# Angle preparation queued one slot later in a fused attention and FFN kernel, with a new prologue order

## The edit

- A block's angle chunks are queued at the end of slot 2 (before: slot 1). The queue is emptied, the residual loaded and the next block's norm queued at the end of slot 5 where a block has one chunk, of slot 6 where it has two (before: slot 5 always).
- In the prologue the first norm handles its two row tiles one after the other, and the first transposes run tile by tile into four PSUM banks (before: both tiles together, two banks in turn).
- The first weight chunk comes and is split as two tiles of 128 rows; the first K and Q products use a tile's high half for all eight banks before its low half.
- Wo is split later, in eight tiles whose high (ScalarE) and low (VectorE) parts are separate queue elements (before: four pairs of twice the size, from the first queue position on).
- In the prologue one step of V is moved between the two halves of the first scores.

```diff
@@ -254,6 +254,38 @@
             bfree[b] = (tl,)
             tok["xt", 0, f] = (th, tl)
             tok["xt_pe"] = t
+
+        def norm_first():
+
+            base = (LN_X, LN_O)
+            halves = [x_sb[:, 0:1024], x_sb[:, 1024:2048]]
+            r0 = ln_rstd(base[0], 1, ln_stats(halves[0], base[0], 0, [tok["x", 0]]))
+            t1 = ln_stats(halves[1], base[1], 0, [tok["x", 1]])
+            tok["xn", 0] = (ln_apply(halves[0], halves[0], base[0], 0, r0),)
+            r1 = ln_rstd(base[1], 1, t1)
+            tok["xn", 1] = (ln_apply(halves[1], halves[1], base[1], 0, r1),)
+
+        def xt_first():
+
+            dsth, dstl = xts[0]
+            done = [None] * 4
+            for tt in range(2):
+                pe.wait(*tok["xn", tt], t_const)
+                for kc in range(KC):
+                    f, o = kc // 2, (kc % 2) * 256 + tt * 128
+                    done[f] = pe.inc(lambda e, f=f, o=o, kc=kc, tt=tt: e.transpose(
+                        bank[4 + f][:, o:o + 128],
+                        x_sb[:, tt * 1024 + kc * 128:tt * 1024 + (kc + 1) * 128], eye[:]))
+            for f in range(4):
+                dh, dl = dsth[:, f * 512:(f + 1) * 512], dstl[:, f * 512:(f + 1) * 512]
+                ac.wait(done[f])
+                th = ac.inc(lambda e, f=f, dh=dh: e.activation(dh, bank[4 + f][:], AF.Copy))
+                dv.wait(th)
+                tl = dv.inc(lambda e, f=f, dh=dh, dl=dl: e.scalar_tensor_tensor(
+                    dl, bank[4 + f][:], 1.0, dh, op0=ALU.mult, op1=ALU.subtract))
+                bfree[4 + f] = (tl,)
+                tok["xt", 0, f] = (th, tl)
+            tok["xt_pe"] = done[3]
 
         def xt_rows(par, waits):
 
@@ -532,6 +564,26 @@
             sp.wait(*waits)
             tok["wl", which, c] = sp.dma(ctr, stage.rearrange("p (a d) -> p a d", d=D), src)
 
+        def tile_load(which, kc, stage, ctr):
+
+            src = w_d[which][kc * 128:(kc + 1) * 128, :]
+            tok["wl", which, kc // 2] = tok["wlt", kc] = sp.dma(ctr, stage, src)
+
+        def tile_hi(which, kc, stage, waits=()):
+            dh = wreg[which][:, kc * 1024:(kc + 1) * 1024]
+            ac.wait(*waits)
+            th = ac.inc(lambda e: e.activation(dh, stage, AF.Copy))
+            tok["wh", which, kc // 2] = tok["wth", which, kc] = th
+
+        def tile_lo(which, kc, stage):
+            dh = wreg[which][:, kc * 1024:(kc + 1) * 1024]
+            dl = wreg[which][:, 8192 + kc * 1024:8192 + (kc + 1) * 1024]
+            th = tok["wth", which, kc]
+            dv.wait(th)
+            tl = dv.inc(lambda e: e.scalar_tensor_tensor(
+                dl, stage, 1.0, dh, op0=ALU.mult, op1=ALU.subtract))
+            tok["wt2", which, kc] = tok["wc", which, kc // 2] = tok["w", which] = (th, tl)
+
         def weight_hi(which, c, stage, waits=()):
             dh = wreg[which][:, c * 2048:(c + 1) * 2048]
             ac.wait(tok["wl", which, c], *waits)
@@ -553,16 +605,18 @@
         def first_kq(which):
 
             t = [None] * 8
-            for c in range(4):
-                pe.wait(*tok["wc", which, c], *tok["xt", 0, c])
-                for m in range(8):
-                    if c == 0:
-                        pe.wait(*bfree[m])
-                    for kc in (2 * c, 2 * c + 1):
-                        xh = xth[:, kc * 256:(kc + 1) * 256]
-                        xl = xtl[:, kc * 256:(kc + 1) * 256]
-                        for i, (a, r) in enumerate(three(wh(which, kc, m * 128, 128),
-                                                         wl(which, kc, m * 128, 128), xh, xl)):
+            for kc in range(KC):
+                th, tl = tok.get(("wt2", which, kc), tok["wc", which, kc // 2])
+                xh = xth[:, kc * 256:(kc + 1) * 256]
+                xl = xtl[:, kc * 256:(kc + 1) * 256]
+                for lows in range(2):
+                    pe.wait(*((tl,) if lows else (th, *tok["xt", 0, kc // 2])))
+                    for m in range(8):
+                        if kc == 0 and lows == 0:
+                            pe.wait(*bfree[m])
+                        terms = three(wh(which, kc, m * 128, 128), wl(which, kc, m * 128, 128), xh, xl)
+                        for i in ((2,) if lows else (0, 1)):
+                            a, r = terms[i]
                             f = lambda e, m=m, a=a, r=r, s=(kc == 0 and i == 0), z=(kc == 7 and i == 2): \
                                 e.matmul(bank[m][:, 0:256], a, r, start=s, stop=z)
                             if kc == 7 and i == 2:
@@ -991,16 +1045,18 @@
         f32o, f32w = wreg[3][:].bitcast(F32), wreg[2][:].bitcast(F32)
         st_a = [(f32o[:, i * 2048:(i + 1) * 2048], c_w[i]) for i in range(4)]
         st_b = [(f32w[:, i * 2048:(i + 1) * 2048], c_wb[i]) for i in range(4)]
-        for c in range(4):
+        tiles0 = [st_a[0][0][:, i * 1024:(i + 1) * 1024] for i in range(2)]
+        for kc, ctr in ((0, c_w[0]), (1, c_w[5])):
+            tile_load(0, kc, tiles0[kc], ctr)
+        for c in range(1, 4):
             weight_load(0, c, *st_a[c])
         for c in range(4):
             weight_load(1, c, *st_b[c])
-        weight_hi(0, 0, st_a[0][0])
-        for f in ln_x(False):
-            f()
-        weight_lo(0, 0, st_a[0][0])
-        for f in range(4):
-            xt_fill(f, ())
+        norm_first()
+        xt_first()
+        for kc in range(2):
+            tile_hi(0, kc, tiles0[kc], [tok["wlt", kc]])
+            tile_lo(0, kc, tiles0[kc])
         load_x(x_d, 1, [tok["xt_pe"]])
         for c in range(4):
             if c > 0:
@@ -1022,19 +1078,30 @@
         steps = v_steps(0, 0)
         run(steps, 2)
         scores(0, 0, 0)
+        run(steps, 1)
         scores(0, 0, 1)
-        run(steps, 2)
+        run(steps, 1)
         later = []
 
-        def wo_pair(c):
-            weight_pair(3, c, st_o[c % 2][0], [x for i in range(4) for x in tok["wc", 2, i]])
-            tok["wo_hi"], tok["wo_stage"] = tok["w", 3]
-
-        later += [lambda: wo_pair(0), lambda: wo_pair(1)]
+        def wo_tile(kc, low):
+            c, h = kc // 2, kc % 2
+            stage = st_o[c % 2][0][:, h * 1024:(h + 1) * 1024]
+            if low:
+                tile_lo(3, kc, stage)
+                tok["wo_hi"], tok["wo_stage"] = tok["w", 3]
+            else:
+                tile_hi(3, kc, stage, [tok["wl", 3, c], *(x for i in range(4) for x in tok["wc", 2, i])])
+
+        def wo_parts(k0):
+            return ([lambda: wo_tile(k0, False)]
+                    + [lambda k=k: (wo_tile(k, True), wo_tile(k + 1, False)) for k in range(k0, k0 + 3)]
+                    + [lambda: wo_tile(k0 + 3, True)])
+
+        later += [lambda: None] * 5 + wo_parts(0)
         later += [lambda c=c: weight_load(3, c, *st_o[c % 2], tok["wc", 3, c - 2]) for c in (2, 3)]
-        later += [lambda: None, lambda: wo_pair(2), lambda: wo_pair(3)]
-
-        pend = []
+        later += [lambda: None] * 4 + wo_parts(4)
+
+        pend, done = [], 5
         for g in range(NB):
             last = g == NB - 1
             for s in range(HP):
@@ -1107,14 +1174,16 @@
                         load_x(x2_d, 0, [*gone, tok["x2"]])
                     elif NB > 1:
                         load_x(x2_d, 1, [*gone, tok["x2"]])
-                if s == 1 and g > 0:
-                    for i in range((g - 1) * 16 // (NB - 2), min(g * 16 // (NB - 2), 16)):
+                if s == 2 and g > 0:
+                    chunks = range((g - 1) * 16 // (NB - 2), min(g * 16 // (NB - 2), 16))
+                    for i in chunks:
                         later += trig_chunk(i)
-                if s == 5:
+                    done = 5 if len(chunks) < 2 else 6
+                if s == done:
                     while later:
                         later.pop(0)()
                     load_res(g)
-                if s == (2 if last else 5) and NB > 1:
+                if s == (2 if last else done) and NB > 1:
                     later += ln_x()
                 if s == 7 and g == NB - 2:
                     load_trig([tok["trig_st"], tok["kq", 0, g + 1, 7], tok["kq", 1, g + 1, 7]])
```

## The computation

```python
def attn(x, wq, wk, wv, wo):               # blocks of W = 256 rows, H = 16 heads
    q, k, v = proj(wq), proj(wk), proj(wv)  # x @ w.T, split into blocks and heads
    k2, v2 = [previous block, this block] of k and v
    scores = einsum('bhjqd,bhjkd->bhjqk', q, k2) / sqrt(64)
    scores = where(band & in_sequence, scores, neg)   # band: qi + 1 <= ki <= qi + 256
    return (softmax(scores) @ v2, heads joined) @ wo.T

def ffn(x, theta, phi, theta_noise, phi_noise):
    real = x @ cos(theta + theta_noise)
    imag = x @ sin(phi + phi_noise)
    return sqrt(real * real + imag * imag)

x = x + layernorm(attn(layernorm(x), wq, wk, wv, wo))
x = x + layernorm(ffn(layernorm(x), theta, phi, theta_noise, phi_noise))
```

## Baseline

| what | value |
|---|---|
| median of 3 runs | 2694.57 us (2693.46 to 3006.41) |
| profiled execution, its own time | 2678.75 us |
| span in the profile, slowest core | 2677.2 us (cores: 2659.3 to 2677.2) |
| TensorE matmul (PE) busy | 2554.7 us, 95% |
| VectorE (DVE) busy | 1399.7 us, 52% |
| ScalarE (ACT) busy | 973.8 us, 36% |
| GpSimd (POOL) busy | 534.2 us, 20% |
| PE on the chain of work that ended last | 83% of the span |
| granted TensorE clock, mean of a core | 0.980 to 0.984 of full speed |

### Profiler output for the unedited kernel

The page is one execution under the profiler, slowest core; times in us unless marked ns, Lnnn a source line. Parts: engine busy times, 40 slices in busy tenths (PEclk is TensorE's granted clock), DMA queues, the critical chain, the costliest instruction groups (busy, mean ns, idle before and its releaser), DMA issues.

```text
span 2677.2 us, 47088 instructions; the slowest of 8 cores (2659.3 to 2677.2 us)
## 1 busy us (share of the span) xinstructions
PE 2554.7 (95%) x16752; PEld 1547.1 (58%) x16752; DVE 1399.7 (52%) x2796; ACT 973.8 (36%) x2189; POOL 534.2 (20%) x676
## 2 busy tenths in 40 slices
PE   7899999999999998999999999999999999999998
PEld 6556565657565756565656566666654444444443
DVE  5544444444454544444545454444546466766675
ACT  4433242424242424242433333333434234433333
POOL 0112121222222222212222222121213111111111
PEclk9999999999999998999999999999999999999999
DMA  7112121212121212112121212121261655555563
GB/s 255 64 32 65 33 64 32 64 35 61 40 56 40 56 40 77 51 56 64 33 64 33 71 27 70 41 67 44 64 189 41 211 142 123 132 138 140 150 150 75
DMA packets 261654, 213.50 MB, mean 80 GB/s; under 512 B 178224, under 2 KB 227632, under 8 KB 260400
## 3 DMA queue, kind: packets, MB, share of 16 engines
q1 hardware_dynamic: 261424, 210.49, 29.0%
HBM read 117.64 MB, written 50.33 MB: 63 GB/s over the span
## 4 chain that ended last, share of the span: by engine, by line
PE 83%; DMA 5%; DVE 4%; issue 3%; POOL 2%; ACT 2%; SPq 1%; DVEq 0%; ACTq 0%; POOLq 0%
PE pb L907 19%; PE pb L292 18%; PE pb L367 13%; PE pb L333 12%; PE pb L432 7%; PE pb L509 6%; PE pb L473 5%; PE pb L703 3%; DMA r_sb<-thb 2%; PE pb L567 2%; DMA x<-r_sb 1%; POOL r_sb L394 1%; DVE stats L449 1%; SPq L59 1%; DMA r_sb<-phb 1%
## 5 line engine op out<-in xcount | busy, mean ns | idle before, releaser
L292 PE MATMUL pb<-xth,wreg 128*128 128x256 bf16 x3840 | 713.8, 278 | 0.0
L461 POOL TENSOR_SCALAR p_sb<-p_sb,stats 128x384 f32<-128x384 f32 (+2 forms) x512 | 357.2, 709 | 1377.6 <-DVE stats L457 821.1
L452 ACT ACTIVATE p_sb<-pb,stats 128x384 f32<-128x384 f32 (+2 forms) x512 | 287.4, 562 | 835.9 <-DVE stats L449 805.4
L292 PE MATMUL pb<-xtl,wreg 128*128 128x256 bf16 x1920 | 533.2, 278 | 0.0
L292 PEld LDWEIGHTS pb<-xth,wreg 128*128 128x128 bf16 x3840 | 381.6, 99 | 120.6 <-issue 70.2
L447 DVE TENSOR_TENSOR pb<-pb,mask_s 128x256 f32<-128x256 f32 (+1 forms) x512 | 209.9, 410 | 294.9 <-PE pb L432 294.7
L367 PE MATMUL pb<-wreg,aoh 128*128 128x512 bf16 x1024 | 309.8, 379 | 0.0
L333 PE MATMUL pb<-wreg,xth 128*128 128x512 bf16 x1024 | 305.0, 379 | 4.0 <-ACT q_sb L311 2.6
L432 PE MATMUL pb<-k_sb,q_sb 64*128 64x384 f32 (+2 forms) x1408 | 233.9, 433 | 74.7 <-ACT p_sb L452 74.7
L449 DVE TENSOR_REDUCE stats<-pb 128x1 f32<-128x384 f32 (+2 forms) x512 | 272.8, 533 | 54.6 <-DVE pb L447 2.3
L482 DVE COPY pt_sb<-pb 128x384 f32<-128x384 f32 (+2 forms) x256 | 135.4, 529 | 197.2 <-PE pb L473 196.9
(11 more groups left out here) (109 smaller groups left out, 3141.6 us busy)
## 6 DMA issues: line engine op xcount, KB each, us to landing
x_sb<-x SPq DMA_DIRECT2D x64, 512.0 KB, 5.3
r_sb<-x SPq DMA_DIRECT2D x32, 512.0 KB, 6.0
x<-r_sb SPq DMA_DIRECT2D x32, 512.0 KB, 2.7
wreg<-x SPq DMA_DIRECT2D x32, 512.0 KB, 7.7
y<-wreg SPq DMA_DIRECT2D x64, 256.0 KB, 2.7
trig<-o_sb SPq DMA_DIRECT2D x64, 128.0 KB, 2.0
sums<-o_sb SPq DMA_DIRECT2D x32, 256.0 KB, 3.4
wreg<-trig SPq DMA_DIRECT2D x4, 2048.0 KB, 19.8
```

The costliest lines, as they stand in the source:

```text
L292: e.matmul(bank[b][:, 0:256], a, r, start=s, stop=z)
L452: texp = ac.inc(lambda e, e2=e2, pu=pu, sc=sc: e.activation(pu, sc, AF.Exp, bias=stats[:, col + e2:col + e2 + 1], scale=1.0, accum_out=sta ...
L461: tok["p", e2, qs] = po.inc(lambda e, e2=e2, pu=pu: e.tensor_scalar(pu, pu, stats[:, col + 4 + e2:col + 5 + e2], 1.0, op0=ALU.mult, op1=AL ...
```

## On the chip

The edit saved 4.8% of the run time.

The change makes the kernel faster: the ratio of the times is 0.9522, with a 95% interval of 0.9504 to 0.9541. It takes 2564.1 us (2562.70 to 2564.35) against 2693.46 us (2689.18 to 2694.57) before; all times here are medians without those executions in which one die ran at a visibly lower clock.

The account below looks back on a forecast made before the run. TensorE was taken to bound the attention stage; 65 us idle, 40 us clock, 3.9 us transposes and 4 us Wo split sum to 113 us, less 13 us taken back, giving 2595 us, range 2568 to 2640.

Parts of the forecast that it names:

- The main cause: Attention stage: VectorE's in-order angle sum waits for its load, 96.6 us; three queue positions later, about 9 us, nearly all vanishes.
- The clock: Attention stage: after each TensorE wait the granted clock drops, losing about 3 us; over 14 blocks about 40 us.
- The idle time: Attention stage: of TensorE's 74.7 us waiting for exponentials in 17 waits, about 65 us would go.
- the 13 us taken back: Deduction: sine, splits and two table loads meet slot 4's exponentials, and Wo pieces meet slots 1 to 3 of block 0.
- what the sum was taken from: The time before, 2694.57 us, from which the 113 us, less 13 us taken back, came off to give 2595 us.
- The late split of Wo: Removes part of a stretch that loses 3.4 us idle and 1.6 us of clock, say 4 us.
- The four-bank transposes: The first transposes, on four banks, remove 3.9 us.
- The strongest way to the other side: Delayed ScalarE work makes TensorE wait as long in slot 4 as in slot 3: 2710 us; slower had chance 0.03.

## Review

### Why the prediction was right in its mechanism and too cautious in its size

**The main cause, right.** The prediction said that TensorE idles because VectorE, working in order, stands at the angle sum until its load lands, and that three queue positions are about as long as that wait. That is what the runs show. In the traces VectorE's waits for these loads fell from 96.6 to 7.5 us, TensorE's wait for the exponentials from 74.7 to 1.0 us. With the move of the angles alone the kernel took 2573.6 us against 2686.8 before; with everything but that move 2673.8; with the whole change but the sum alone put back beside its load 2681.5, no faster than before (ratio 0.9998, 0.9968 to 1.0027). A block took 131 us before (1837.0 us for 14) where the prediction reads some 125; nothing hangs on it, as the sum now starts 9.5 us behind the start of the copy in block 1, where about 9 us were estimated.

**The clock, right in kind.** About 40 us were forecast for the half clock after each idle; the same matmuls of the stage took 34.1 us less busy time (1754.6 to 1720.6). In the kernel before, each idle of 5.6 to 7.2 us in blocks 1 to 7 was followed by a stretch of 5 us or more at a granted clock of 0.50, that is 1.2 GHz; after, the grant stays at 1.00 through the same slots. The forecast took block 1 for all fourteen: the idles of 3.3 to 4.6 us in blocks 8 to 14 dropped the grant too, but in four of these blocks (8, 10, 12 and 14) it came back after about half as long. The Trainium skill, page "TensorE: Matmul & The Clock Gate", section "HAM oscillation — how this bites in real kernels", describes the same pattern, a wait for a transfer that drops the clock again for the next piece of work; the trace agrees, with its 0.50, though here it is VectorE that waits for the transfer and TensorE behind it.

**The idle time, a little low.** 65 of the 74.7 us were forecast to go, and 73.7 went.

**The step that failed: the 13 us taken back.** The prediction added up 113 us and took 13 off again: it let the sine, the splits and two table loads (1.28 us each in the traces) collide with the exponentials of the next slot while TensorE runs at full speed, and the pieces of Wo with the first slots of block 0. The sine and the exponentials do meet, but the meeting was moved, not added: in block 1 VectorE waits once 1.71 us for a pair of exponentials where it otherwise waits 0.87, in the kernel before as after. The two waits, and TensorE's waits at the product with V in the stage of the angles after:

```profile
248.60 0.17 DVE L457 RECIPROCAL stats<-stats 128x2 f32<-128x2 f32 x1 [1.71 <-ACT p_sb L452]
239.31 0.17 DVE L489 RECIPROCAL stats<-stats 128x2 f32<-128x2 f32 x1 [1.71 <-ACT p_sb L484]
PE pb L541 <- DVE pt_sb L514: 5.7, 14, 0.4
```

What reaches TensorE is 0.4 us per block, 5.7 us in all, already inside the 105.8 us that this stage gained; its idle time of all kinds fell by 71.7 us there. The stage in which Wo is split became shorter too, by 8.3 us. So the term was forecast at 13 us, and the stages show no loss for it.

Without the deduction the forecast is 113 us, and the span fell by 114.8 (2677.2 to 2562.4). That these lie so close is in part luck: 65 us of idle time were forecast and 71.7 came in the stage of the angles, 40 us of clock and 34.1 came, 4 us for Wo and 8.3 came, 3.9 us for the first transposes and 0.3 came. The misses nearly cancel.

**The second failed step: what the sum was taken from.** The rows came from an execution of 2678.75 us, and the sum was taken from 2694.57 us, which is the longest of the fifteen executions of the kernel before that count here (2668.82 to 2694.57). The wait differs from core to core, and the slowest core counts. In the profiled execution cores 0 and 1 wait 73.6 and 74.7 us for the exponentials and end after 2673.3 and 2677.2 us; the other six wait 57.3 to 59.8 us and end after 2659.3 to 2664.2 us. The row of core 3 (2660.6 us) in the waits of TensorE:

```profile
PE pb L432 <- ACT p_sb L452: 57.3, 17, 5.8
```

After the change the cores lie within 6 us (2556.4 to 2562.4), and executions within 2 us. So removing the wait also removed the spread: with the move of the angles alone the executions lie between 2572.65 and 2574.42 us, with everything but that move between 2669.06 and 2680.9. That the longer executions of the kernel before owe their time to longer waits is not shown, as only one was traced; their granted clocks fit it (slowest core at 0.978 in one of 2690.8 us, 0.982 in one of 2668.82). The 15.8 us between 2678.75 and 2694.57 stood in no row of the trace that the sum was made from. With the two steps put right, the forecast 113 us come off 2678.75, which gives 2566 us, where 2564.1 were measured; the forecast was 2595 us and its lower bound 2568 us.

**The small terms.** The late split of Wo was given 4 us; the stage in which it lies became 8.3 us shorter, and the low clock there is gone (0.84 to 1.00 between 100 and 110 us). No run has the split of Wo alone. The four-bank transposes were given 3.9 us and brought, with the rest of the new prologue, 0.3 us at the last Q product between the two slowest cores and 1.4 us between the medians of all cores, as the section on the hardware tells. All parts but the angles together were worth 9.5 us on top of the angles.

**The strongest way to the other side** was that the delayed ScalarE work would make TensorE wait as long one slot later. It did not, at 5.7 us in 14 waits. That the late sine and what follows it can have a price is suggested where the sum waits as before: with them late and the sum early the kernel took 2681.5 us, with all early 2673.8 us.

### What to carry to other kernels

An instruction whose only fault is that it waits for a transfer can stop everything queued behind it on its engine: look in the waits of the engine that is not the bottleneck for a transfer, and compare the wait with the work that can be put ahead of it. Sum the idle time and the low clock that follows it, and expect the bottleneck's own queue to swallow short delays: one position of three brought most of the gain here. Take the sum from the time of the execution that the rows come from. When only the slowest of several cores counts, a wait that varies from core to core can cost more than the profile of one execution shows.

### What the runs showed of the hardware that was not expected

With the angle sum one queue position behind its load, TensorE's idle times of up to 2.7 us, 25 of them with 26.3 us in all on the slowest core, left the mean grant of every core at 0.996 or more, although the grant fell to 0.50 for some 3 us after three of them (2.07, 2.22 and 2.60 us), while the 17 idle times of up to 7.2 us in the kernel before, 74.7 us in all, went with 0.980.

At the start the first K products run at half their later pace although the granted clock column reads 1.00. After, the first transposes begin at 10.82 us instead of 11.87 us, and the first K products at 16.7 us instead of 19.4 us, but the slow pace lasts until about 22.5 us instead of 21.1 us. Three stretches of the whole change (busy us and instructions of PE, PEld, DVE, ACT and POOL, then granted clock, DMA share and GB/s):

```profile
16.70:19.60 2.90, 2.89 (x14) 2.10 (x15) 2.52 (x3) 2.63 (x3) 0.00 (x0) 1.00 0.97 312
19.60:22.50 2.90, 2.90 (x16) 2.05 (x14) 2.90 (x2) 1.79 (x1) 0.00 (x0) 1.00 0.94 285
22.50:24.00 1.50, 1.50 (x16) 1.34 (x15) 1.30 (x1) 0.56 (x1) 0.00 (x0) 1.00 1.05 333
```

Fourteen and sixteen matmuls stand in 2.9 us and then sixteen in 1.5 us. At half pace 5.8 us (16.7 to 22.5) lose 2.9 us, and before 1.7 us (19.4 to 21.1) lost 0.8, so some 2.1 of the 2.7 us won at the start are given back, by this estimate; the end of the first products moved by 0.3 us. These are two cores, and the slow pace differs between the cores of one execution: after, core 0 has eleven and twelve matmuls a us from 18 us on, and core 1 still seven at 23 us. Over the eight cores the median start of the first K products moved from 20.6 to 17.9 us and that of the first V product from 63.7 to 62.3 us. On cores 3 and 5 the same pace of seven matmuls a us stands beside a grant of 0.50 (core 5, 17 to 20 us), so the 1.00 at the start of core 2 does not seem to be the clock that it had. What ends the slow pace was not tried.
